# Two chained transformer layers on eight cores: the experts' attention cut to the 15 used head-query tiles in three units, the first attention in half-pair units

### Which function is being tuned?

```python
# first attention (16 heads, head size 16)
scores = jnp.einsum('bhqd,bhkd->bhqk', q, k) * attn_scale[0]
mask = (idx[None, :] > idx[:, None]) & same_block
scores = jnp.where(mask[None, None], -jnp.inf, scores)
w = jax.nn.softmax(scores, axis=-1)
out = jnp.einsum('bhqk,bhkd->bhqd', w, v)
...
# experts' attention, the last part (e_cnt 4, h 8, d 256, dh 32)
attn = jnp.einsum('bhqd,bhkd->bhqk', q, k) * scale
attn = jax.nn.softmax(attn, axis=-1)
attn_out = jnp.einsum('bhqk,bhkd->bhqd', attn, v)
attn_out = attn_out.transpose(0, 2, 1, 3).reshape(b, t, d)
for e in range(e_cnt):
    sl = slice(e * n, (e + 1) * n)
    m = d // 2 ** e
    xm = attn_out[:, sl, :m]
    out = jnp.einsum('bnm,om->bno', xm, o_w[:m, :m]) + o_b[:m]
```

### What was edited?

The experts' attention computes only the 15 used tiles, as three units of heads: (2, 3) with 256 queries each, (4, 5, 6, 7) with 128 each, and (0, 1) with 512 and 384. The first two units put all their heads in one bank per key tile, so one exponential serves them. The value product, whose weights are values beside ones, already gives every row of a head's sum beside its output; VectorE now inverts those 32 rows directly and multiplies, in place of the copy, the transposes and the spread. Loads of head stacks are divided over three DMA queues, and the four experts' outputs are added and stored at the end, in two stores. In the first attention the unit is half a pair (512 queries), so there are 16 units of 16 steps, each with its own row of maxima, its own copy of the sums, and a product with a folded identity that adds the two partial sums; scores use three banks throughout, and the first half of the attention's output is finished inside the last unit.

```diff
+    UNITS = 2 * PAIRS
     SLOTS = 3
     MAX_ROW = 96
     STEPS = 2 * 2 * NT
-    MAXES = 2 * NT * 2
+    UNIT_STEPS = 2 * NT
+    GROUPS = UNIT_STEPS // QUAD
+    COLUMNS = NT
+    MAXES = 2 * NT
...
+    DEN_STEP, BACK_STEPS = 9, (12, 15)
+    RING_UNITS = UNITS - 3
...
+    def maxes_by(self, unit, step):
+
+        lead = min(self.LEAD, self.START + (self.LEAD - self.START) * (unit * self.UNIT_STEPS + step + 1) // self.STEPS)
+        return min(self.ITEMS * self.UNITS, self.ITEMS * (unit + 1) + lead + self.ITEMS * (step + 1) // self.UNIT_STEPS)
...
     def head_of(self, step):
 
-        kt = step // QUAD
-        return kt, step % QUAD // 2 ^ kt // (NT // 2), step % 2
-
-    def group_of(self, half, side):
-
-        return 2 * half + side
-
-
-class ExpertPairs:
-
-
-    PAIRS = HE // 2
-    PAIRS_OF_TILE = P // HDE // 2
+        half, at = divmod(step, self.UNIT_STEPS)
+        return (at // 2 + half * NT // 2) % NT, half, step % 2
...
+    UNITS = ((2, 3), (4, 5, 6, 7), (0, 1))
     MAX_ROW = 3 * HDE
-    STEPS = 2 * NT
-    MAXES = 2 * NE * 2
-    ITEMS = MAXES + 1
     RING = 4
     START = 6
-    LEAD = 9
     TURN_DELAY = 3
-    PROBS = 4
+    PROBS = 8
     SIDE = 64
+    SHORT = 2
+    LAG = 2
...
+    def __init__(self):
+
+        self.steps = [(u, kt, slots) for u in range(len(self.UNITS)) for kt in range(NT) for slots in self.banked(u)]
+        self.last_step = {(u, kt): n for n, (u, kt, _) in enumerate(self.steps)}
+        self.values_at, at, first = {}, 0, 0
+        for u in range(len(self.UNITS)):
+            for kt in range(NT):
+                at = max(at + (len(self.values_at.get(at, ())) == 2), self.last_step[u, kt] + self.LAG, first)
+                self.values_at.setdefault(at, []).append((u, kt))
+            first = at + 3
+        self.norm_at = {max(n for n, v in self.values_at.items() if (u, NT - 1) in v) + 1: u for u in range(len(self.UNITS) - 1)}
+
+    def queries(self, head):
+
+        return P * sum(D >> e > head * HDE for e in range(NE))
+
+    def width(self, u):
+
+        return max(self.queries(h) for h in self.UNITS[u])
+
+    def banked(self, u):
+
+        slots = range(len(self.UNITS[u]))
+        return [slots] if len(slots) * self.width(u) <= HALF else [[s] for s in slots]
+
...
+    def items_by(self, n):
+
+        return min(len(self.stream()), self.maxes(0) + 1 + self.START + 3 * (n + 1) // 2)
+
+    def columns(self, u, slots):
+
+        return {s: slice(i * self.width(u), i * self.width(u) + self.queries(self.UNITS[u][s])) for i, s in enumerate(slots)}
+
+    def rows(self, head):
+
+        at = self.SIDE * (head % 2)
+        return slice(at + HDE * (head % 2), at + HDE * (head % 2) + HDE), slice(at + HDE * (1 - head % 2), at + HDE * (1 - head % 2) + HDE)
...
-        FIVE_BANKS = (s0.PAIRS - 2) * s0.STEPS + 26
-        SCORE_BANKS = [psB[0][:, :], psB[1][:, :], psO[:, HALF:T], psA[0][:, 0:HALF], psA[0][:, HALF:T]]
+        BACK_BANKS = (psA[0][:, HALF:T], psB[0][:, :])
+        SCORE_BANKS = [psB[0][:, :], psB[1][:, :], psO[:, HALF:T]]
 
         def pair_bank(u):
 
-            n = u % 3 if u < FIVE_BANKS else u % 5
-            return n, SCORE_BANKS[n]
+            return u % 3, SCORE_BANKS[u % 3]
...
+        def expert_stacks(queue, heads):
+
+            seen = set()
+            for h in heads:
+                u = next(u for u, members in enumerate(se.UNITS) if h in members)
+                s, f, row = se.UNITS[u].index(h), h * HDE // P, h * HDE % P
+                for level, made in (("H", e_high), ("L", e_low)):
+                    for name, parts in (("k", se.K_PARTS), ("q", se.Q_PARTS)):
+                        if (f, level, name) not in seen:
+                            queue.wait_ge(made.sem, made.at(E_PROJECTIONS.index((name, f)) + 1))
+                            seen.add((f, level, name))
+                        for i in (i for i, part in enumerate(parts) if part == level):
+                            at = slice(i * HDE, (i + 1) * HDE)
+                            n = se.queries(h)
+                            dst = k_e[u][at, s, :] if name == "k" else q_e[u][at, s * se.width(u):s * se.width(u) + n]
+                            src = HLe[f][name + level][row:row + HDE, 0:T if name == "k" else n]
+                            e_stack_in[h].on(queue.dma_start(dst.bitcast(F32), src.bitcast(F32)))
...
+        def expert_sums(u, s):
+
+            half = 1 if u == 0 or s >= 2 else 0
+            return psO[:, half * HALF:half * HALF + se.queries(se.UNITS[u][s])]
...
+                expert_stacks(sp, (2, 0, 1))
+                for u in range(len(se.UNITS)):
+                    expert_row(u)
...
+                pool.wait_ge(in_first.sem, in_first.at(4))
+                fold_set.on(pool.tensor_tensor(fold[:], ident[:, 0:2 * CS], ident[:, 2 * CS:4 * CS], ALU.add))
...
+                expert_stacks(pool, (3, 6, 7))
...
+                expert_stacks(act, (4, 5))
+                for n, (u, kt, slots) in enumerate(se.steps):
+                    act.wait_ge(e_score_ps.sem, e_score_ps.at(n + 1))
+                    if n >= se.PROBS:
+                        before, key_tile, _ = se.steps[n - se.PROBS]
+                        act.wait_ge(e_pv_done.sem, e_pv_done.at(before * NT + key_tile + 1))
+                    w = list(se.columns(u, slots).values())[-1].stop
+                    e_exp_done.on(act.activation(probs_e[n % se.PROBS][:, 0:w], expert_bank(n)[1][:, 0:w], ACT.Exp))
...
-                def normalise_pair(p, bank):
-
-                    recip.on(dve.reciprocal(rden[:], bank.rearrange("p (n r) -> p n r", r=CS)[:, :, HD0]))
-                    dve.wait_ge(recip.sem, recip.at(p + 1))
-                    for half in range(2):
-                        g = s0.group_of(half, 0)
-                        heads = attn_tok[:, half * NT // 2:(half + 1) * NT // 2, :].rearrange("p t (h d) -> p t h d", d=HD0)[:, :, 2 * p:2 * p + 2, :]
-                        parts = bank.rearrange("p (c g r) -> p c g r", g=QUAD, r=CS)[:, :, g:g + 2, 0:HD0]
-                        scale = rden[:].rearrange("p (c g) -> p c g", g=QUAD)[:, :, g:g + 2].unsqueeze(3).to_broadcast([P, NT // 2, 2, HD0])
-                        ins = dve.tensor_tensor(heads, parts, scale, ALU.mult)
-                        if half == 0:
-                            normed.on(ins)
-                    return ins
+                def normalise_unit(unit, bank):
+
+                    p, half = divmod(unit, 2)
+                    parts = bank[:, 0:HALF // 2].rearrange("p (c s r) -> p c s r", s=2, r=CS)
+                    recip.on(dve.reciprocal(rden[:].rearrange("p (c s) -> p c s", s=2), parts[:, :, :, HD0]))
+                    dve.wait_ge(recip.sem, recip.at(unit + 1))
+                    heads = attn_tok[:, half * NT // 2:(half + 1) * NT // 2, :].rearrange("p t (h d) -> p t h d", d=HD0)[:, :, 2 * p:2 * p + 2, :]
+                    scale = rden[:].rearrange("p (c s) -> p c s", s=2).unsqueeze(3).to_broadcast([P, NT // 2, 2, HD0])
+                    return dve.tensor_tensor(heads, parts[:, :, :, 0:HD0], scale, ALU.mult)
...
+                def expert_norm(u):
+
+                    dve.wait_ge(e_pv_done.sem, e_pv_done.at((u + 1) * NT))
+                    if u:
+                        dve.wait_ge(e_out_ready.sem, e_out_ready.at(HEADS_BY[u]))
+                    for s, h in enumerate(se.UNITS[u]):
+                        kept, den = se.rows(h)
+                        n = se.queries(h)
+                        e_inverse.on(dve.reciprocal(rec_e[kept, s // 2 * n:(s // 2 + 1) * n], expert_sums(u, s)[den, :]))
+                    for s, h in enumerate(se.UNITS[u]):
+                        kept, _ = se.rows(h)
+                        n, to = se.queries(h), h * HDE % P
+                        dve.wait_ge(e_inverse.sem, e_inverse.at(HEADS_BY[u] + s + 1))
+                        e_out_ready.on(dve.tensor_tensor(attn_e[h * HDE // P][to:to + HDE, 0:n], expert_sums(u, s)[kept, :],
+                                                         rec_e[kept, s // 2 * n:(s // 2 + 1) * n], ALU.mult))
...
+                take_expert_items(se.maxes(0) + 1 + se.START)
+                for n in range(len(se.steps)):
+                    if n in se.norm_at:
+                        expert_norm(se.norm_at[n])
+                    take_expert_items(se.items_by(n))
+                expert_norm(len(se.UNITS) - 1)
+                for n in range(NE):
+                    add_expert(n)
...
-                def turn_sums(p, bank):
-
-                    pe.wait_ge(out_copied.sem, out_copied.at(p + 1))
+                def turn_sums(unit, bank):
+
+                    pe.wait_ge(out_copied.sem, out_copied.at(unit + 1))
                     for c in range(HALF // P):
-                        ins = pe.transpose(bank[:, c * P:(c + 1) * P], osum[:, c * P:(c + 1) * P], ident[:])
+                        ins = mm(bank[:, c * 2 * CS:(c + 1) * 2 * CS], osum[:, c * P:(c + 1) * P], fold[:], True, True)
...
```

(142 more changed lines are left out.)

449 lines of the change are left out of this document (157 added, 292 removed).

### What did one profiled run look like?

How to read it: one execution, slowest core, us unless ns; L and a number is a source line. 1 busy time by engine, 2 the same in 40 slices (tenths; PEclk the granted TensorE clock), 3 DMA queues, 4 the chain that set the end, 5 groups by cost and what they waited for, 6 DMA issues and landing times.

```text
span 563.4 us, 6592 instructions; the slowest of 8 cores (556.5 to 563.4 us)
## 1 busy us (share of the span) xinstructions
PE 496.5 (88%) x2144; PEld 273.8 (49%) x2144; DVE 397.5 (71%) x823; ACT 268.0 (48%) x470; POOL 191.5 (34%) x279
## 2 busy tenths in 40 slices
PE   1699999999999999999959988689983778899996
PEld 1465434544455555444536666455742564444432
DVE  2559999999988988813389989530793677776502
ACT  1211456676798966686412432324480042245552
POOL 3700133545567777775410000441014444000000
PEclk9999999999999999999969999899998768599998
DMA  7736321121303040050000000000004005512000
GB/s 192 244 59 104 91 71 25 34 40 18 58 1 58 1 71 8 1 206 0 1 0 2 0 2 0 0 1 0 2 0 128 21 1 129 123 39 47 1 27 11
DMA packets 15986, 25.59 MB, mean 45 GB/s; under 512 B 7712, under 2 KB 11328, under 8 KB 15696
## 3 DMA queue, kind: packets, MB, share of 16 engines
q1 hardware_dynamic: 15776, 25.08, 18.8%
q0 software_dynamic: 176, 0.10, 0.1%
HBM read 12.53 MB, written 1.57 MB: 25 GB/s over the span
## 4 chain that ended last, share of the span: by engine, by line
PE 69%; DVE 19%; issue 5%; DMA 3%; ACT 2%; POOL 1%; SPq 0%; POOLq 0%; DVEq 0%
PE psA L580 26%; PE psO L580 22%; PE psB L580 16%; DVE q_t L418 2%; DVE maxes_e L1488 2%; DVE masked_sink L1120 2%; DVE max_clear L1123 2%; DMA wmod<-in_wmod 1%; DVE mid L1318 1%; DVE sp_l L1422 1%; PE psA L1739 1%; DMA yT<-u_scratch 1%; PE psA L1636 1%; DVE stats L1235 1%; DMA u_scratch<-u_sb 1%
## 5 line engine op out<-in xcount | busy, mean ns | idle before, releaser
L580 PE MATMUL psA<-k_slot,q_slot 96*128 96x512 f32 x256 | 107.5, 443 | 1.8 <-DVE max_all L1120 0.9
L926 ACT ACTIVATE probs<-psB 128x512 f32<-128x512 f32 x161 | 91.3, 600 | 35.6 <-PE psB L580 35.2
L1120 DVE CUSTOM_DVE_ANT_0 masked_sink<-psA,mask_qk,max_clear 128x512 bf16<-128x512 f32 x128 | 90.7, 742 | 0.2
L1123 DVE TENSOR_REDUCE max_clear<-psA 128x1 f32<-128x512 f32 x128 | 84.4, 683 | 7.5 <-PE psA L580 7.0
L580 PEld LDWEIGHTS psA<-k_slot,q_slot 96*128 96x128 f32 x256 | 47.2, 189 | 61.0 <-DVE max_all L1120 38.6
L580 PE MATMUL psO<-probs,v_mem 128*17 128x512 f32 x512 | 67.4, 598 | 0.9 <-POOL probs L783 0.9
L580 PE MATMUL psB<-q_slot,k_slot 97*128 97x512 f32 x161 | 64.2, 405 | 0.0
L926 ACT ACTIVATE probs<-psO 128x512 f32<-128x512 f32 x79 | 47.4, 600 | 17.8 <-PE psO L580 17.5
L782 POOL TENSOR_SCALAR probs<-probs 128x256 f32<-128x256 f32 x64 | 25.8, 403 | 78.8 <-ACT probs L926 78.5
L1036 ACT ACTIVATE probs_e<-psB 128x512 f32<-128x512 f32 x56 | 30.7, 594 | 44.6 <-PE psB L580 44.4
L1488 DVE TENSOR_REDUCE maxes_e<-psA 128x1 f32<-128x512 f32 x64 | 40.1, 683 | 15.9 <-PE psA L580 15.7
(11 more groups left out here) (280 smaller groups left out, 828.6 us busy)
## 6 DMA issues: line engine op xcount, KB each, us to landing
w_late<-in_w_late SPq DMA_DIRECT2D x1, 2816.0 KB, 10.5
k_slot<-split_kH SPq DMA_DIRECT2D x32, 64.0 KB, 2.4
q_slot<-split_qH SPq DMA_DIRECT2D x32, 64.0 KB, 2.4
k_e_slot<-split_e_kH SPq DMA_DIRECT2D x16, 128.0 KB, 2.3
wmod<-in_wmod SPq DMA_DIRECT2D x1, 1536.0 KB, 17.6
x<-in_x SPq DMA_DIRECT2D x4, 256.0 KB, 7.4
wmod<-in_wmod SPq DMA_DIRECT2D x1, 1024.0 KB, 14.7
k_slot<-split_kL SPq DMA_DIRECT2D x16, 64.0 KB, 2.5
```

Source lines behind the costliest of these rows:

```text
L580: return nc.tensor.matmul(o, l, r, start=first, stop=last, **kw)
L926: exp_done.on(act.activation(probs[group % 2][:, j, :], pair_bank(u)[1], ACT.Exp))
L1120: ins = dve.tensor_tensor_reduce(masked_sink[r % 2][:], item_bank(k), mask_qk[:, HALF - P - c:2 * HALF - P - c], 1.0, clear, ALU.add, ALU. ...
L1123: ins = dve.reduce_max(clear, item_bank(k), AX.X)
```

### What were the times without the change?

| | before |
|---|---|
| median of 2 runs | 572.87 us (565.26 and 580.47) |
| the profiled execution's own time | 565.54 us |
| its span, slowest core (6) | 563.4 us |
| spans of the 8 cores | 556.5 to 563.4 us |
| busy, share of the span | PE 88%, VectorE 71%, ScalarE 48%, GpSimd 34% |
| first attention's stretch, 26 to 266 us | PE busy 235.4 us, VectorE 201.0 us |
| of it, 26 to 110 us | PE 81.8, VectorE 75.6 us; PE's weight loads of max items idle 20 us for VectorE |
| 266 to 290 us | PE busy 15.7 of 24 us |
| experts' attention and end, 470 to 563 us | scores from 484, last value product at about 549 |
| granted TensorE clock | 1.00 from 26 to 266 us; 0.59 at 472 to 480, 0.50 at 480 to 490, 0.97 and 1.00 behind it |

### What did the forecast say?

TensorE was taken to pace the experts' attention, VectorE's reductions just under it. Gains of 27 + 4 + 2.5 + 5, written as 38 us, from 565 us, with allowance for new waits, gave 530 us; range 516 to 547 us.

### Did it help?

Slower: a run takes 1.7% more time than it did.

The change made the kernel slower. The median is 574.76 us (11 runs, 570.24 to 583.75) against 571.51 us before (10 runs, lowest 564.69); the ratio, from the runs of either kernel in which no die was slowed, is 1.0173 with a 95% interval of 1.0133 to 1.0213: slower beyond the noise, but whether by 2% stays undecided. The prediction was 530 us, with 516 to 547 us as the range. The profiled execution of after has a span of 571.4 us on core 3; its medians of the two dies are 567.7 and 567.5 us, against 560.3 and 560.0 us before.

The account below looks back on a forecast made before the run.

Parts of the forecast that it names:

- new waits: Whole kernel: allowance for waits the change might add, taking the forecast to 530 us.
- experts' loop: Experts' attention loop: fewer max items and score and value columns take its 65 us to 38 us, 27 us gone.
- before the loop: Chain ahead of the experts' loop: 8 reductions instead of 16, less a 1.2 us split and second-queue loads; 4 us gone.
- behind it: After the experts' loop: issue and turning go, whole-row reciprocals of about 3.4 and 2.6 us come; 14.5 us become about 12.
- first attention: First attention: extra turnings and row transposes cost about 6 us, earlier scores and overlap return 11 us; net 5 us gone.
- the way to a slower time: Both attentions: 2.5 us stalls at 16 boundaries plus half clock in the sparser experts' loop, 580 us; slower given 0.02.
- The extra turnings: First attention: eight more turnings at 0.6 us, with row transposes, cost about 6 us.
- The earlier start: First attention: scores start 16 reductions, 11 us, earlier, where TensorE idled for VectorE; part of 11 us counted back.
- the first half's overlap: End of first attention: first half's output and normalisation overlap the last unit, where 8 us were idle.
- The way to a slower time that was named for the first attention: First attention: half-pair units stall TensorE 2.5 us at each of 16 boundaries, for the row's DMA and copied sums.

### Why was the prediction wrong?

It forecast 530 us and got the sign wrong as well: the change measured 1.7% slower. Its sum against the stages (median of the eight cores, us; its terms make 38.5, written as 38, and it added 3 for new waits):

| term | forecast | measured |
|---|---|---|
| experts' loop | -27 | -9.2 |
| before the loop | -4 | +1.1 |
| behind it | -2.5 | +4.5 |
| first attention | -5 | +8.7 |
| feed-forward part up to the experts' | not in it | +1.9 |

The largest cause is the granted clock: the shortened experts' loop ran mostly at half clock, which took about 15 us of what its smaller work was worth (an estimate, worked out below), so that the loop gained 9.2 us; a costlier first attention (8.7 us) used that up, and a longer tail did the rest. With dummy products put into TensorE's waits, and nothing else changed, the kernel fell from 574.8 to 564.1 us; with the reciprocals replaced by copies as well, to 544.3 us in the best of four runs, the only one with all eight cores within 5.2 us of each other.

- **The loop's work, 65 us to 38 us.** The step that failed is that this term has no clock in it. The loop took 59.0 us in the median, 62.6 us on the slowest core. The eight cores of one execution, which run the same program, price the clock (us at half clock inside the loop, twice the missing part of the granted clock, then the loop):

| core | 7 | 2 | 0 | 5 | 6 | 1 | 3 | 4 |
|---|---|---|---|---|---|---|---|---|
| at half clock | 15.6 | 19.9 | 37.5 | 39.7 | 41.3 | 51.0 | 53.8 | 53.8 |
| loop | 49.2 | 50.2 | 57.5 | 58.8 | 59.2 | 61.3 | 62.5 | 62.6 |

A straight line through them gives 0.36 us for each us at half clock and 43.8 us for a loop with none, an estimate. With the reciprocals replaced by copies, the six cores without a stretch at 0.81 give 0.37 and 39.2 us, and with the waits filled as well the loop, its few dummy products included, was measured at 39.3 us at granted clock 1.00. So of the 59.0 us some 39 are the loop's work, 4.6 the reciprocals, which the forecast 38 us included, and 15 the clock. The removal of the work was right, the 38 us some 6 us too low, and the clock was the large miss. The Trainium skill, in "TensorE: Matmul & The Clock Gate" under "HAM oscillation", describes a loop that falls back to half rate at each wait and counts half of the throttled time as lost; this trace agrees in kind, with 0.36 in place of 0.5.

- **The clock was in the prediction only as the way to a slower time.** It said that a sparser loop at half clock could eat all that was removed, and gave slower 0.02; part of that came, as about 15 of the 27 us. (Its 580 us for that case is not the sum of its terms: 530 and 40 for stalls and 27 make 597.) The profile of before had the sign for it. From 470 to 487 us, with 16 reductions as the pace, the clock was at half, and it came back only where TensorE had no wait left (core 3):

```profile
469.00:483.00 14.00, 11.56 (x23) 5.83 (x22) 13.41 (x24) 0.00 (x0) 0.00 (x0) 0.54 0.56 132
483.00:500.00 17.00, 17.00 (x61) 7.28 (x59) 11.45 (x20) 8.77 (x16) 0.00 (x0) 0.88 0.24 56
```

- **The reciprocals.** That they grow by 6.25 ns a column was read rightly: 512 columns took 3.35 us, 384 took 2.56. The sum was not: it took the tail from 14.5 to 12 us, counted from 549 us, but value products ran until 554.7 us, and the 7.4 us of issue in the chain that ended last lay over them. The tail before is 8.7 us from the last value product; after, it is 13.2 us, and with copies 8.3 us. So this term is +4.5 us where -2.5 was forecast. The two norms inside the loop, 4.3 and 5.0 us on VectorE, left TensorE idle for 4.5 to 5.9 and for 3.3 to 3.9 us; copied, for 1.8 to 3.2 us and for under 1 us. The Trainium skill, in "VectorE: DVE Perf Modes" under "First, the fixed hardware budget", has the reciprocal as an iterative divide repeated 8 times; here a column costs 6.2 ns against 0.98 ns for a copy ((682 - 557) / 128), or 6.3 times.
- **Before the loop, 4 us to be gone.** It was 1.1 us more: the reductions of the first unit were indeed half as many (14.4 to 10.8 us up to the first exponential), but all eight heads' stacks were loaded at once by three queues, and landed in 4 to 5 us instead of 2.3, so the first reduction came 11.6 instead of 6.9 us after the keys' projection. With the first unit's stacks loaded alone it came at 7.3 us, but the first exponential then came 3.9 us later behind it, as the other stacks were late. The Trainium skill, in "DMA: Bandwidth & Descriptors" under "Issuing engines are not separate DMA queues", says that loads started by different engines run on the same 16 DMA engines and interleave; the landings here agree.
- **The first attention, net 5 us to be gone.** It was 8.7 us more; with this part alone changed the stage took 275.9 us, with only the experts' part changed 267.3, as before. The extra turnings were put at 8 times 0.6 us, as if the new turning cost what the old one did. It does not: the folding product takes eight records, 0.81 us from its start to the next instruction's, for each of 16 units, where four transposes took 0.41 us for each of 8 pairs. That is 13.0 against 3.3 us, or +9.7 us. With plain transposes in its place the stage was 6.1 us shorter. The earlier start was real (the first exponential came 5.5 us sooner, where 11 were counted), and the first half's overlap shortened the stretch from the last exponential to the feed-forward part by 4.0 us (18.9 to 14.9, core 2), but the last two units grew by 6.0 us (22.8 to 28.8) with the work moved into them. And the units ahead of them took some 4 us more than their turnings explain, for a reason not isolated, so most of the earlier start was lost again. In all, only about 1 us came back (9.7 against 8.7), where 11 were counted.
- **The way to a slower time that was named for the first attention**, a stall of 2.5 us at each of 16 boundaries, did not come: TensorE waited 0.6 us in all for a row of maxima there. What slowed it was instructions, not waits.
- **Open.** What takes the clock and what gives it back is not isolated. On core 2 it fell in each of the three waits; but with the waits filled core 1 fell after waits of 1.2 and 0.5 us, in products of 128 columns, and core 0 stayed at 0.50 from 492 to 521 us with TensorE busy 29.00 of 29 us. In the changed kernel core 3 stood at 0.50 from 525 to 540 us, busy 15.00 of 15 us. Whether waits or narrow products decide was not tested: the dummy products were wide and filled waits at the same time. Nor was a correct cheaper folding or inversion tried; the kernels with copies leave out the inversion, those with plain transposes the adding of the two partial sums. The 1.9 us of the feed-forward part are unexplained.

### What carries over to other kernels?

When work is taken out of a loop that TensorE paces, ask which engine paces it next, and whether TensorE will keep its clock in the sparser loop; here much of the gain came only when the waits went with the work. A stretch of before that is as sparse as the new loop and stands at half clock is the sign to look for. An operation whose cost grows by the column, such as a reciprocal, belongs on the narrowest form of its data (per query, before it is spread over rows, as the kernel before did it), above all in the tail. And where an engine is saturated, count a replaced instruction by its records: the new form has its own price.

### What did the hardware show?

- The same loop of the same program took from 49.2 us, with 16 us of it at clock 0.50, to 62.6 us, with 54 us at 0.50, on cores of one execution. Adding 84 dummy products made the kernel 10.7 us faster.
- TensorE stayed at 0.50 for 29 us without a wait (core 0 of the filled kernel; 93 records):

```profile
492.00:521.00 29.00, 29.00 (x93) 18.62 (x93) 16.37 (x25) 7.16 (x12) 0.00 (x0) 0.50 0.00 1
```

- A third level of the granted clock, 0.81, held for whole stretches on several cores together: on cores 4 to 7 through the filled loop (490 to 508 us, core 6):

```profile
490.00:508.00 18.00, 17.95 (x89) 11.71 (x88) 13.46 (x21) 6.92 (x12) 0.00 (x0) 0.81 0.00 1
```

The Trainium skill, in "TensorE: Matmul & The Clock Gate", Part 1, has 13/16 (0.8125) as a limit that takes a whole die when three of its cores run dense matmuls; this row agrees with the level, and the other cores of its die with the extent. But it did not always take a whole die: filled and copied together, cores 2, 3, 6 and 7 stood at 0.81 in the loop, and cores 0 and 1, 4 and 5 never did. The filled loops at 0.81 took 49.8 us, less than the 51.6 to 51.9 us of cores 1 to 3, which had 17 us at half clock.
- The folding product with only 64 moving columns takes 0.10 us a record from start to start (0.81 / 8), the same as a transpose of 128 columns (0.41 / 4): the columns do not set the pace there.
